# Second cross-attention of a two-layer Flamingo block, computed in the layout of x

## Chip, cores and metric

One core of one Trainium2 chip runs the whole program in one launch. The metric is the device time of that launch in microseconds (us).

## What is computed

x has 32 batches of 64 channels by 512 positions, flattened to 2048 rows (batch, channel) by 512 columns. The layers are: a cross-attention with projections, a stream mixer with Sinkhorn scaling, the cross-attention of this case, and a mixture of experts. Cut to the part that the change touches:

```python
def _L1_xattn_ref(q, k, v):          # q = layernorm(x) over the 512 columns
    B, C, N = q.shape                # 32, 64, 512
    H, dh = 8, C // 8                # 8 heads of 8 channels
    qh = q.transpose(0, 2, 1).reshape(B, N, H, dh)
    kh = k.transpose(0, 2, 1).reshape(B, N, H, dh)
    vh = v.transpose(0, 2, 1).reshape(B, N, H, dh)
    qh = softmax(qh, axis=3)         # over the 8 channels of a head
    kh = softmax(kh, axis=1)
    kvs = einsum('bnhd,bnhe->bhde', kh, vh)
    out = einsum('bnhd,bhde->bnhe', qh, kvs)
    return out.transpose(0, 2, 3, 1).reshape(B, C, N)
...
x = x + tanh(g_xattn[1]) * _L1_xattn_ref(layernorm(x), ctx, ctx)
```

## The kernel before, in words

x stays in SBUF as x_all, 16 tiles of 128 rows (two batches of 64 channels) by 512 columns. The program is a chain of blocks; each block gives every engine its own instruction list, and a barrier of all engines stands between two blocks. The block of this case starts at line 1336 (the part of PE), after the stream mixer's last row statistics, and is followed by the block of the experts. The key-value matrices kv1_all (one 128 x 128 block-diagonal matrix a tile) have been made in the first stage already, and the row mean and variance mv and the inverse deviation rstd at the end of the mixer's block.

Order within the block is written by hand: staged() (line 766 on) gives each engine a list of (step, lag). In slot s the engine issues each step of its list, in the list's order, for tile s minus the lag. Eight slots are written out, slots 8 to 15 are four turns of a hardware loop of two slots each (helper lines 780 and 192), and the last ones are written out again. Buffers are double (place is the parity of the tile), semaphores say when a buffer may be read or written: at_least(engine, semaphore, k - 1) makes a step wait until tile k - 2 has passed the named step.

Before the change a tile goes this way. ACT normalises it into y2c (line 1370). PE turns its four 128 x 128 parts with transposes (line 1343), so that the 8 channels of a head lie side by side along the free axis of a PSUM bank. DVE takes the maximum of each group of 8 (line 1431) and subtracts it (line 1436). ACT takes the exponential e2 (line 1376). POOL adds halves and then quarters of each group (lines 1396 and 1403), DVE adds the last two (line 1441) and takes the reciprocal rc2 (line 1446), and POOL multiplies e2 by it, spread over the group, into p2 (line 1409). PE turns p2 back (line 1351), ACT copies it out of PSUM (line 1381), PE multiplies it by the tile's key-value matrix kvf (line 1359; POOL has copied kvf at line 1390), and DVE adds tanh(g) times the product to x_all (line 1425). Then DVE takes the row statistics of the new tile (helper lines 800, 805 and 809). After the last tile DVE makes rstd for the next block (helper lines 196 to 207).

The lists that set the order of issue:

```python
staged(nc.tensor, ((back, 3), (turn, 0), (product, 3)), DEPTH)
staged(nc.scalar, ((norm, 0), (copy, 3), (exps, 1)), DEPTH)
staged(nc.gpsimd, ((probs, 2), (halve, 1), (quarter, 1), (keys_values, 2)), DEPTH)
staged(nc.vector, ((sums_, 2), (row_maxima, 1), (inverse, 2), (shift, 1), (update, 4), (rows.second, 5),
                   (rows.first, 4), (rows.third, 5)), DEPTH, own, 2 * 3)
```

Of the kernel before, what the change touches and what calls it, by code (L numbers as in the profile page):

```python
# [55 lines left out]
def flamingo_program(nc, x, ctx_kv, wq, wk, wv, wo, bo, rms_gain, gates, w24, base24, sig_gate, w_branch,  # L56
# [4 lines left out]
    ROWS, N = x.shape  # L61
# [24 lines left out]
    with ctx:  # L86
# [3 lines left out]
        def sem(name):  # L90
            return ctx.enter_context(nc.semaphore(name))
# [1223 lines left out]
        with ExitStack() as R:  # L1315
# [3 lines left out]
            NG = N // DH1  # L1319
            y2c, q2, e2, p2, qT = (rc(n, [P, 2, N]) for n in ("y2c", "q2", "e2", "p2", "qT"))  # L1320
            offset = rc("offset", [P, T])
            half_sums, quarter_sums = rc("half_sums", [P, 2, NG, DH1 // 2]), rc("quarter_sums", [P, 2, NG, DH1 // 4])
            mx2, su2, rc2 = (rc(n, [P, 2, NG]) for n in ("mx2", "su2", "rc2"))
            kvf = rc("kvf", [P, 2, P])
            names = ("c2_y", "c2_yT", "c2_sub", "c2_exp", "c2_rcp", "c2_p", "c2_pT", "c2_qT", "c2_o", "c2_kv", "c2_x")
            y_rdy, y_trn, sub_rdy, exp_rdy, rcp_rdy, p_rdy, p_trn, qT_rdy, o_rdy, kvf_rdy, x_rdy = (sem(n) for n in names)
            offset_ready, halved, quartered = Again(mt_done, 1), Again(ct_done, T), Again(ct_copied, T)
            DEPTH = 5

            def grouped(z):  # L1330
                return z.rearrange("p (g d) -> p g d", d=DH1)

            def spread_g(v):
                return v.unsqueeze(2).broadcast_to([P, NG, DH1])

            with nc.Block() as block:
                @block.tensor
                def _(pe):
                    def turn(k, place):
                        at_least(pe, y_rdy, k + 1)  # L1340
                        at_least(pe, sub_rdy, k - 1)
                        for c in range(NC):
                            last = nc.tensor.transpose(psum[place][:, c * P:(c + 1) * P],
                                                       y2c[:, place, c * P:(c + 1) * P], ident)
                        last.then_inc(y_trn, 1)

                    def back(k, place):
                        at_least(pe, p_rdy, k + 1)
                        at_least(pe, qT_rdy, k - 1)
                        for c in range(NC):  # L1350
                            last = nc.tensor.transpose(psum[2 + place][:, c * P:(c + 1) * P],
                                                       p2[:, place, c * P:(c + 1) * P], ident)
                        last.then_inc(p_trn, 1)
# [933 lines left out]
```

## Time and profile before

| | |
|---|---|
| median of 3 runs | 1522.35 us (1519.39 to 1527.14) |
| the profiled execution's own time | 1520.37 us |
| its span, first to last instruction | 1518.4 us |
| mean granted TensorE clock | 0.88 |
| busy over the whole span | PE 1193.6, DVE 1017.2, ACT 765.9, POOL 733.9 us |
| first instruction of the block to the next block's first | 859.03 to 934.83 us |

The profile is of one execution; 2.0 us of its time lie around the span. The busy sums cover several stages with different limits; what the block of this case is limited by is read within its own 76 us. PE is TensorE's matmuls and PEld its weight loads, DVE is VectorE, ACT ScalarE, POOL GpSimd. PEclk is the granted clock: 1.0 is 2.4 GHz and 0.5 is 1.2 GHz. A matmul of f32 with 512 columns shows as two records on PE. A name such as y2c<-x_all is output<-input; bank is PSUM. L192, L780 and L196 to L207 are helper lines that many places share.

### The profile page before, as it was taken

The numbers are of one execution on the slowest core, as the hardware profiler recorded it, in microseconds if no ns is written. First come the engines' busy times: TensorE is split into PE (matmuls) and PEld (weight loads), VectorE is DVE, ScalarE is ACT, GpSimd is POOL, SyncE is SP. The second block draws the span as 40 slices with busy tenths as digits, with TensorE's granted clock in tenths as the row PEclk, the third lists the DMA queues.
The fourth block names the chain that finished last, engine by engine and source line by source line (L and its number), as shares of the span: only waits on it lengthen the run. The fifth ranks groups of instructions, "written<-read, shape, count | busy, mean of one in ns | idle before, by whom it ended". The sixth has DMA issues, their size and how long they took to land. (4 is left out here: it accounts for less than half of the span.)

```text
span 1518.4 us, 29972 instructions
## 1 busy us (share of the span) xinstructions
PE 1193.6 (79%) x8231; PEld 932.5 (61%) x8231; DVE 1017.2 (67%) x2648; ACT 765.9 (50%) x1833; POOL 733.9 (48%) x735
## 2 busy tenths in 40 slices
PE   4689999999999977600059665687999999989997
PEld 3466666666666666600059623455887888877885
DVE  7988888888788748699977687885433333333338
ACT  4678778777788732277745342111333333333331
POOL 3688788887888830000046362001355554544540
PEclk8999999999999986555579896557999999999998
DMA  7355445554455421240000003205669798999977
GB/s 248 119 169 161 131 152 165 167 161 143 140 161 167 149 79 62 81 155 0 0 1 0 0 1 123 74 2 205 167 115 266 165 230 262 276 263 273 274 161 277
DMA packets 92026, 218.06 MB, mean 144 GB/s; under 512 B 15200, under 2 KB 15456, under 8 KB 87328
## 3 DMA queue, kind: packets, MB, share of 16 engines
q1 hardware_dynamic: 73440, 172.17, 33.1%
q0 software_dynamic: 18496, 44.78, 15.0%
q8 instruction: 46, 0.75, 0.2%
q14 instruction: 44, 0.36, 0.1%
HBM read 125.29 MB, written 91.62 MB: 143 GB/s over the span
## 5 line engine op out<-in xcount | busy, mean ns | idle before, releaser
L1686 POOL DMA_INDIRECT xg<-normed,token_of x79 | 77.6, 982 | 236.1 <-DVE slot_weight L2149 114.7
L2130 DVE TENSOR_TENSOR xt_lo<-bank,xt_hi 128x512 fp32r<-128x512 f32 x89 | 61.6, 692 | 176.1 <-ACT xt_hi L1937 176.1
L1693 POOL DMA_INDIRECT routed<-out_sb,comb x79 | 125.4, 1588 | 74.6 <-DMA routed<-out_sb,comb 54.4
L595 POOL TENSOR_TENSOR folded<-eq 128x256 f32<-128x256 f32 x128 | 118.1, 923 | 87.6 <-ACT eq L554 87.2
L1803 PE MATMUL bank<-ring_hi,xt_hi 128*128 (+1 forms) x356 | 149.3, 419 | 10.4 <-SPq L1623 8.5
L1803 PE MATMUL bank<-ring_hi,xt_lo 128*128 (+1 forms) x356 | 141.9, 398 | 0.0
L1803 PE MATMUL bank<-ring_lo,xt_hi 128*128 (+1 forms) x356 | 140.7, 395 | 0.0
L1919 ACT ACTIVATE silu<-bank 128x256 f32<-128x256 f32 x95 | 36.6, 385 | 197.3 <-PE bank L1803 197.3
L601 POOL TENSOR_TENSOR pq_sb<-eq,rq 128x512 f32<-128x512 f32 x128 | 135.2, 1057 | 0.0
L687 DVE TENSOR_REDUCE nmax<-bank 128x1 f32<-128x512 f32 x128 | 88.1, 688 | 64.3 <-PE bank L445 61.9
L1221 PE MATMUL bank<-pre,y 128*128 128x128 f32 x128 | 17.9, 285 | 142.3 <-DVE y L1280 142.3
L616 POOL TENSOR_TENSOR piece_lo<-piece,piece_hi 128x512 fp32r<-128x512 f32 x96 | 122.9, 1280 | 7.7
L543 ACT ACTIVATE ek<-bank,nmax 128x512 f32<-128x512 f32 x128 | 88.1, 688 | 66.0 <-DVE nmax L687 64.8
L1932 ACT ACTIVATE out_sb<-bank,slot_weight 128x512 f32<-128x512 f32 x79 | 54.4, 688 | 115.1 <-DMA routed<-out_sb,comb 62.1
L2118 DVE TENSOR_TENSOR zs<-silu,bank 128x256 f32<-128x256 f32 x95 | 39.9, 420 | 107.5 <-ACT silu L1919 106.9
L457 PE MATMUL bank<-cst,pq_sb 128*128 128x128 f32 x512 | 83.4, 286 | 27.6 <-issue 26.3
L1221 PEld LDWEIGHTS bank<-pre,y 128*128 128x128 f32 x128 | 16.4, 200 | 142.5 <-DVE y L1280 142.5
L1241 POOL TENSOR_TENSOR pre<-cst,pp 128x512 f32<-128x512 f32 x16 | 16.8, 1050 | 163.5 <-SPq L1211 138.4
L536 ACT ACTIVATE ekT<-bank 128x512 f32<-128x512 f32 x128 | 75.8, 592 | 36.6 <-PE bank L436 36.1
L701 DVE TENSOR_TENSOR qs<-bank,mx 128x512 f32<-128x512 f32 x128 | 88.5, 692 | 5.5
L554 ACT ACTIVATE eq<-qs 128x512 f32<-128x512 f32 x128 | 80.7, 631 | 22.6 <-DVE qs L701 17.1
L436 PE MATMUL bank<-cst,ek 128*128 128x128 f32 x512 | 78.6, 276 | 13.9 <-ACT pT L549 12.9
(346 smaller groups left out, 3511.8 us busy)
## 6 DMA issues: line engine op xcount, KB each, us to landing
ring_hi<-w_hi SPq DMA_DIRECT2D x18, 1536.0 KB, 7.7
ring_lo<-w_lo SPq DMA_DIRECT2D x18, 1536.0 KB, 12.9
w_hi<-piece_hi SPq DMA_DIRECT2D x96, 256.0 KB, 2.1
w_lo<-piece_lo SPq DMA_DIRECT2D x96, 256.0 KB, 2.4
piece<-in_wgu SPq DMA_DIRECT2D x64, 256.0 KB, 3.6
routed<-zeros SPq DMA_DIRECT2D x34, 256.0 KB, 3.1
piece<-in_wd SPq DMA_DIRECT2D x32, 256.0 KB, 3.0
comb<-routed SPq DMA_DIRECT2D x32, 256.0 KB, 4.7
```

The costliest lines, as they stand in the source:

```text
L436: last = nc.tensor.transpose(tr[:, i * P:(i + 1) * P], ek[:, (s - 1) % 2, i * P:(i + 1) * P], ident)
L457: last = nc.tensor.transpose(tr[:, h * P:(h + 1) * P], pq_sb[:, (s - 3) % 4, h * P:(h + 1) * P], ident)
L543: nc.scalar.activation(ek[:, s % 2, :], pk[:, :], ACT.Exp, bias=nmax[:, s:s + 1], accum_out=sk[:, parity, s:s + 1]).then_inc(ek_ready, 1)
L554: nc.scalar.activation(eq[:, s % 4, :], qs[:, s % 2, :], ACT.Exp).then_inc(eq_ready, 1)
L595: nc.gpsimd.tensor_tensor(folded[:, (s - 1) % 2, :, :], e[:, :, 0:D // 2], e[:, :, D // 2:D], ALU.add).then_inc(half_summed, 1)
L601: nc.gpsimd.tensor_tensor(pq_sb[:, k, :].rearrange("p (h d) -> p h d", d=D), eq[:, k, :].rearrange("p (h d) -> p h d", d=D), rq[:, k, :].u ...
L616: nc.gpsimd.tensor_tensor(piece_lo[:, place, :], piece[:, place, :], piece_hi[:, place, :].bitcast(f32), ALU.subtract).then_inc(piece_spli ...
L687: nc.vector.tensor_reduce(nmax[:, s:s + 1], pk[:, :], AX, ALU.max, negate=True).then_inc(kmax_ready, 1)
L701: nc.vector.tensor_tensor(qs[:, s % 2, :].rearrange("p (h d) -> p h d", d=D), logits, mx[:, s % 2, :].unsqueeze(2).broadcast_to([P, HEADS, ...
L1686: G.indirect_dma_start(xg[:, j % 4, :], None, normed, bass.IndirectOffsetOnAxis(index, 0)).then_inc(xg_loaded[j % 4], 16)
L1693: G.indirect_dma_start(routed[a % 2], bass.IndirectOffsetOnAxis(row_to[:, a:a + 1], 0), out_sb[:, a % 3, :], None, compute_op=ALU.add).the ...
L1803: last = nc.tensor.matmul(gu_bank[n % 2][:, :].rearrange("p (r m i) -> p r m i", r=1, m=2), v[:, c, :], w[:, :, :, c, :], start=(c == 0 an ...
```

## The change

The tile keeps the layout of x: rows are channels, columns are positions. ACT takes exp(rstd * x + offset) straight from x_all, with no maximum subtracted (a layer-normalised row of 512 values is bounded by the root of 512, and exp of it stays within f32). The sum over the 8 channels of a head runs over partitions: PE multiplies by kv_mask, a constant 128 x 128 matrix with 16 blocks of 8 x 8 ones on its diagonal, which leaves each head's sum in all 8 of its rows. ACT takes the logarithm of the bank and the exponential of its negative. POOL multiplies e2 by that inverse element by element into p2, and PE multiplies p2 by kvf as before. A table load for the set that holds both exp and log is written at the head of ACT's part. DVE keeps the update and the row statistics. The lags are shorter.

```diff
--- before.py
+++ after.py
@@ -1316,71 +1316,52 @@
             def rc(name, shape):
                 return R.enter_context(nc.sbuf_tensor(name, shape, f32))
 
-            NG = N // DH1
-            y2c, q2, e2, p2, qT = (rc(n, [P, 2, N]) for n in ("y2c", "q2", "e2", "p2", "qT"))
+            e2, inv, logs2, p2 = (rc(n, [P, 2, N]) for n in ("e2", "inv", "logs2", "p2"))
             offset = rc("offset", [P, T])
-            half_sums, quarter_sums = rc("half_sums", [P, 2, NG, DH1 // 2]), rc("quarter_sums", [P, 2, NG, DH1 // 4])
-            mx2, su2, rc2 = (rc(n, [P, 2, NG]) for n in ("mx2", "su2", "rc2"))
             kvf = rc("kvf", [P, 2, P])
-            names = ("c2_y", "c2_yT", "c2_sub", "c2_exp", "c2_rcp", "c2_p", "c2_pT", "c2_qT", "c2_o", "c2_kv", "c2_x")
-            y_rdy, y_trn, sub_rdy, exp_rdy, rcp_rdy, p_rdy, p_trn, qT_rdy, o_rdy, kvf_rdy, x_rdy = (sem(n) for n in names)
-            offset_ready, halved, quartered = Again(mt_done, 1), Again(ct_done, T), Again(ct_copied, T)
+            names = ("c2_exp", "c2_sum", "c2_log", "c2_inv", "c2_p", "c2_o", "c2_kv", "c2_x")
+            exp_rdy, sum_rdy, log_rdy, inv_rdy, p_rdy, o_rdy, kvf_rdy, x_rdy = (sem(n) for n in names)
+            offset_ready = Again(mt_done, 1)
             DEPTH = 5
-
-            def grouped(z):
-                return z.rearrange("p (g d) -> p g d", d=DH1)
-
-            def spread_g(v):
-                return v.unsqueeze(2).broadcast_to([P, NG, DH1])
 
             with nc.Block() as block:
                 @block.tensor
                 def _(pe):
-                    def turn(k, place):
-                        at_least(pe, y_rdy, k + 1)
-                        at_least(pe, sub_rdy, k - 1)
-                        for c in range(NC):
-                            last = nc.tensor.transpose(psum[place][:, c * P:(c + 1) * P],
-                                                       y2c[:, place, c * P:(c + 1) * P], ident)
-                        last.then_inc(y_trn, 1)
-
-                    def back(k, place):
+                    def group_sums(k, place):
+                        at_least(pe, exp_rdy, k + 1)
+                        at_least(pe, log_rdy, k - 1)
+                        nc.tensor.matmul(psum[place][:, :], kv_mask, e2[:, place, :], start=True, stop=True).then_inc(sum_rdy, 1)
+
+                    def product(k, place):
                         at_least(pe, p_rdy, k + 1)
-                        at_least(pe, qT_rdy, k - 1)
-                        for c in range(NC):
-                            last = nc.tensor.transpose(psum[2 + place][:, c * P:(c + 1) * P],
-                                                       p2[:, place, c * P:(c + 1) * P], ident)
-                        last.then_inc(p_trn, 1)
-
-                    def product(k, place):
-                        at_least(pe, qT_rdy, k + 1)
                         at_least(pe, kvf_rdy, k + 1)
                         at_least(pe, x_rdy, k - 1)
-                        nc.tensor.matmul(psum[4 + place][:, :], kvf[:, place, :], qT[:, place, :],
+                        nc.tensor.matmul(psum[4 + place][:, :], kvf[:, place, :], p2[:, place, :],
                                          start=True, stop=True).then_inc(o_rdy, 1)
 
-                    staged(nc.tensor, ((back, 3), (turn, 0), (product, 3)), DEPTH)
+                    staged(nc.tensor, ((group_sums, 0), (product, 2)), DEPTH)
 
                 @block.scalar
                 def _(act):
+                    nc.scalar.preload_act_table_set("natural_log_exp_and_others")
                     at_least(act, offset_ready, 1)
 
-                    def norm(k, place):
-                        at_least(act, y_trn, k - 1)
-                        nc.scalar.activation(y2c[:, place, :], at(x_all, k), ACT.Identity, bias=at(offset, k),
-                                             scale=at(rstd, k)).then_inc(y_rdy, 1)
-
                     def exps(k, place):
-                        at_least(act, sub_rdy, k + 1)
                         at_least(act, p_rdy, k - 1)
-                        nc.scalar.activation(e2[:, place, :], q2[:, place, :], ACT.Exp).then_inc(exp_rdy, 1)
-
-                    def copy(k, place):
-                        at_least(act, p_trn, k + 1)
-                        at_least(act, o_rdy, k - 1)
-                        nc.scalar.activation(qT[:, place, :], psum[2 + place][:, :], ACT.Copy).then_inc(qT_rdy, 1)
-
-                    staged(nc.scalar, ((norm, 0), (copy, 3), (exps, 1)), DEPTH)
+                        nc.scalar.activation(e2[:, place, :], at(x_all, k), ACT.Exp, bias=at(offset, k),
+                                             scale=at(rstd, k)).then_inc(exp_rdy, 1)
+
+                    def logarithms(k, place):
+                        at_least(act, sum_rdy, k + 1)
+                        at_least(act, inv_rdy, k - 1)
+                        nc.scalar.activation(logs2[:, place, :], psum[place][:, :], ACT.Ln).then_inc(log_rdy, 1)
+
+                    def inverses(k, place):
+                        at_least(act, log_rdy, k + 1)
+                        at_least(act, p_rdy, k - 1)
+                        nc.scalar.activation(inv[:, place, :], logs2[:, place, :], ACT.Exp, scale=-1.0).then_inc(inv_rdy, 1)
+
+                    staged(nc.scalar, ((logarithms, 1), (exps, 0), (inverses, 1)), DEPTH)
 
                 @block.gpsimd
                 def _(pool):
@@ -1389,32 +1370,17 @@
                         nc.gpsimd.sem_inc(passed)
                         nc.gpsimd.tensor_copy(kvf[:, place, :], at(kv1_all, k)).then_inc(kvf_rdy, 1)
 
-                    def halve(k, place):
+                    def probs(k, place):
+                        at_least(pool, inv_rdy, k + 1)
                         at_least(pool, exp_rdy, k + 1)
-                        at_least(pool, quartered, k - 1)
-                        e = grouped(e2[:, place, :])
-                        nc.gpsimd.tensor_tensor(half_sums[:, place, :, :], e[:, :, 0:DH1 // 2], e[:, :, DH1 // 2:DH1],
-                                                ALU.add).then_inc(halved.semaphore, 1)
-
-                    def quarter(k, place):
-                        at_least(pool, halved, k + 1)
-                        at_least(pool, rcp_rdy, k - 1)
-                        h = half_sums[:, place, :, :]
-                        nc.gpsimd.tensor_tensor(quarter_sums[:, place, :, :], h[:, :, 0:DH1 // 4], h[:, :, DH1 // 4:DH1 // 2],
-                                                ALU.add).then_inc(quartered.semaphore, 1)
-
-                    def probs(k, place):
-                        at_least(pool, rcp_rdy, k + 1)
-                        at_least(pool, p_trn, k - 1)
-                        nc.gpsimd.tensor_tensor(grouped(p2[:, place, :]), grouped(e2[:, place, :]),
-                                                spread_g(rc2[:, place, :]), ALU.mult).then_inc(p_rdy, 1)
-
-                    staged(nc.gpsimd, ((probs, 2), (halve, 1), (quarter, 1), (keys_values, 2)), DEPTH)
+                        at_least(pool, o_rdy, k - 1)
+                        nc.gpsimd.tensor_tensor(p2[:, place, :], e2[:, place, :], inv[:, place, :], ALU.mult).then_inc(p_rdy, 1)
+
+                    staged(nc.gpsimd, ((probs, 1), (keys_values, 1)), DEPTH)
 
                 @block.vector
                 def _(dve):
                     V = nc.vector
-                    maxima, totals = [], []
                     rows = RowStats("c2", x_rdy)
 
                     V.scalar_tensor_tensor(out=offset[:, :], in0=mv[:, :, 0], scalar=-1.0, in1=rstd[:, :],
@@ -1426,28 +1392,7 @@
                                                scalar=tanh_g[:, 1:2], in1=at(x_all, k),
                                                op0=ALU.mult, op1=ALU.add).then_inc(x_rdy, 1)
 
-                    def row_maxima(k, place):
-                        at_least(dve, y_trn, k + 1)
-                        maxima.append(own.mark(V.tensor_reduce(mx2[:, place, :], grouped(psum[place][:, :]), AX, ALU.max)))
-
-                    def shift(k, place):
-                        own.wait(maxima.pop())
-                        at_least(dve, exp_rdy, k - 1)
-                        V.tensor_tensor(grouped(q2[:, place, :]), grouped(psum[place][:, :]), spread_g(mx2[:, place, :]),
-                                        ALU.subtract).then_inc(sub_rdy, 1)
-
-                    def sums_(k, place):
-                        at_least(dve, quartered, k + 1)
-                        totals.append(own.mark(V.reduce_sum(su2[:, place, :], quarter_sums[:, place, :, :], axis=AX)))
-
-                    def inverse(k, place):
-                        own.wait(totals.pop())
-                        at_least(dve, p_rdy, k - 1)
-                        V.reciprocal(rc2[:, place, :], su2[:, place, :]).then_inc(rcp_rdy, 1)
-
-                    staged(nc.vector, ((sums_, 2), (row_maxima, 1), (inverse, 2), (shift, 1), (update, 4), (rows.second, 5),
-                                       (rows.first, 4), (rows.third, 5)),
-                           DEPTH, own, 2 * 3)
+                    staged(nc.vector, ((rows.second, 4), (update, 3), (rows.third, 4), (rows.first, 3)), DEPTH, own, 2)
                     own.wait()
                     ln_rstd(own)
```

The first instructions of ACT in the block, before. Each row is a program line, an operation, output<-input and what it waits for (c2_sub is DVE's shift, c2_yT PE's transposes, c2_pT the transposes back, c2_p POOL's product p, mt_done DVE's offset).

```order
L1364 UNCONDITIONAL_BRANCH [waits barrier_Pool_Activation_PE_DVE_SP_release]
L1370 ACTIVATE y2c<-x_all,offset,rstd 128x512 [waits mt_done]
L1370 ACTIVATE y2c<-x_all,offset,rstd 128x512
L1376 ACTIVATE e<-q 128x512 [waits c2_sub]
L1370 ACTIVATE y2c<-x_all,offset,rstd 128x512 [waits c2_yT]
L1376 ACTIVATE e<-q 128x512 [waits c2_sub]
L1370 ACTIVATE y2c<-x_all,offset,rstd 128x512 [waits c2_yT]
L1381 ACTIVATE qT<-bank 128x512 [waits c2_pT]
```

The same place of ACT now (c2_sum is PE's product with the ones, c2_log the logarithm, c2_p POOL's product p):

```order
L1344 UNCONDITIONAL_BRANCH [waits barrier_Pool_Activation_PE_DVE_SP_release]
L1346 ACT_TABLE_LOAD
L1351 ACTIVATE e<-x_all,offset,rstd 128x512 [waits mt_done]
L1357 ACTIVATE logs<-bank 128x512 [waits c2_sum]
L1351 ACTIVATE e<-x_all,offset,rstd 128x512
L1362 ACTIVATE inv<-logs 128x512 [waits c2_log]
L1357 ACTIVATE logs<-bank 128x512 [waits c2_sum]
L1351 ACTIVATE e<-x_all,offset,rstd 128x512 [waits c2_p]
L1362 ACTIVATE inv<-logs 128x512 [waits c2_log]
```

A table load stands ahead of the first exponential, the normalisation and the exponential have become one instruction, and from the third tile on the exponential waits for POOL.

POOL from the third tile's product on, before (ct_done is its own halves, ct_copied its own quarters, c2_rcp DVE's reciprocal):

```order
L1409 TENSOR_TENSOR p<-e,rc 128x512 [waits c2_pT,c2_rcp]
L1396 TENSOR_TENSOR half_sums<-e 128x256 [waits ct_copied,c2_exp]
L1403 TENSOR_TENSOR quarter_sums<-half_sums 128x128 [waits c2_rcp,ct_done]
L1390 COPY kvf<-kv_all 128x128 [waits c2_o]
L1409 TENSOR_TENSOR p<-e,rc 128x512 [waits c2_pT,c2_rcp]
```

And POOL now:

```order
L1377 TENSOR_TENSOR p<-e,inv 128x512 [waits c2_exp,c2_inv]
L1371 COPY kvf<-kv_all 128x128
L1377 TENSOR_TENSOR p<-e,inv 128x512 [waits c2_exp,c2_inv]
L1371 COPY kvf<-kv_all 128x128
L1377 TENSOR_TENSOR p<-e,inv 128x512 [waits c2_o,c2_exp,c2_inv]
L1371 COPY kvf<-kv_all 128x128 [waits c2_o]
```

The two partial sums are gone from POOL; the product p waits for ACT in place of DVE and has two full inputs in place of one full and one spread over groups.

## Rows read from the trace of the kernel before

**Rows 1.** Windows: start:end, us, busy us (instructions) of PE, PEld, DVE, ACT, POOL, PEclk, DMA.

```profile
884.00:924.00 40.00, 25.29 (x95) 11.89 (x93) 34.36 (x82) 17.93 (x28) 24.54 (x41) 0.90 0.00 0
```

**Rows 2.** Lines of the stage: shapes, count, busy us, mean ns, idle before.

```profile
L1376 ACT ACTIVATE e<-q 128x512 f32<-128x512 f32 x16 | 10.1, 630 | 29.7 <-DVE q L1436 29.7
L1381 ACT ACTIVATE qT<-bank 128x512 f32<-128x512 f32 x16 | 9.6, 598 | 7.6 <-PE bank L1351 6.9
L1370 ACT ACTIVATE y2c<-x_all,offset,rstd 128x512 f32 x8 | 6.4, 800 | 0.0
L1425 DVE SCALAR_TENSOR_TENSOR x_all<-bank,tanh_g,x_all 128x512 f32 x8 | 5.9, 738 | 0.0
L800 DVE BATCH_NORM_STATS2 stats<-x_all 128x6 f32 x8 | 5.6, 694 | 0.5
```

**Rows 3.** Timeline of one tile's period: start us, us, engine, line.

```profile
899.88 0.29 DVE L1441 TENSOR_REDUCE su<-quarter_sums 128x64 f32<-128x128 f32 x1 [0.56 <-POOL quarter_sums L1403]
900.08 0.68 DVE L1431 TENSOR_REDUCE mx<-bank 128x64 f32<-128x512 f32 x1
900.18 1.10 PE L1359 MATMUL bank<-qT,kvf 128*128 128x512 f32 x2 [0.36 <-ACT qT L1381]
900.68 0.54 DVE L1446 RECIPROCAL rc<-su 128x64 f32<-128x64 f32 x1
901.30 1.07 POOL L1409 TENSOR_TENSOR p<-e,rc 128x512 f32<-128x512 f32 x1 [1.23 <-DVE rc L1446]
902.59 0.73 POOL L1396 TENSOR_TENSOR half_sums<-e 128x256 f32<-128x256 f32 x1 [0.21 <-ACT e L1376]
903.40 0.40 POOL L1403 TENSOR_TENSOR quarter_sums<-half_sums 128x128 f32<-128x128 f32 x1
903.83 0.29 DVE L1441 TENSOR_REDUCE su<-quarter_sums 128x64 f32<-128x128 f32 x1 [0.48 <-POOL quarter_sums L1403]
```

**Rows 4.** Line 1409 on its own: min/median/max ns, first and last start.

```profile
L1409 POOL TENSOR_TENSOR p<-e,rc x16: 1072/1074/1077, 866.1 to 924.6; 128x512 f32<-128x512 f32 x16
```

**Rows 5.** Timeline: the start of the stage, and PE's second group of transposes.

```profile
859.03 0.18 DVE L1420 SCALAR_TENSOR_TENSOR offset<-mv,rstd 128x16 f32<-128x16 f32 x1 [0.53 <-PEq L1211]
859.25 1.52 ACT L1370 ACTIVATE y2c<-x_all,offset,rstd 128x512 f32<-128x512 f32 x2 [9.76 <-DVE offset L1420]
860.11 1.97 PE L1343 MATMUL bank<-cst,y2c 128*128 128x128 f32 x8 [7.14 <-ACT y2c L1370]
...
864.10 1.12 PE L1343 MATMUL bank<-cst,y2c 128*128 128x128 f32 x4 [2.02 <-ACT y2c L1370]
```

**Rows 6.** Timeline: the start of the scaling stage, table load at line 1074.

```profile
635.90 1.28 ACT L1074 ACT_TABLE_LOAD   x1 [1.77 <-PEq L864]
635.94 0.63 DVE L1104 TENSOR_SCALAR zz<-lg 128x256 f32<-128x256 f32 x1 [0.55 <-PEq L864]
```

**Rows 7.** Timeline: the last product and its update.

```profile
927.57 2.07 PE L1359 MATMUL bank<-qT,kvf 128*128 128x512 f32 x2 [0.69 <-ACT qT L1381]
929.68 0.75 DVE L1425 SCALAR_TENSOR_TENSOR x_all<-bank,tanh_g,x_all 128x512 f32<-128x512 f32 x1 [1.96 <-PE bank L1359]
```

**Rows 8.** POOL with two full inputs: lines, line 595 on its own, timeline at 307.

```profile
L842 POOL TENSOR_TENSOR later_a<-later_a 128x512 fp32r<-128x512 f32 x6 | 7.6, 1269 | 0.5
L595 POOL TENSOR_TENSOR folded<-eq x128: 717/738/1186, 23.8 to 537.8; 128x256 f32<-128x256 f32 x128
306.65 1.52 DVE L640 TENSOR_TENSOR sctx<-ct,sctx 64x512 fp32r<-64x512 f32 x1
307.57 1.18 POOL L595 TENSOR_TENSOR folded<-eq 128x256 f32<-128x256 f32 x1
```

**Rows 9.** Windows of 2 us: busy us of each engine, PEclk.

```profile
868.00:870.00 2.00, 2.00 (x7) 1.28 (x6) 1.48 (x4) 0.60 (x1) 0.69 (x4) 0.50 0.00 0
872.00:874.00 2.00, 1.59 (x6) 0.55 (x5) 1.61 (x4) 0.49 (x1) 0.77 (x3) 1.00 0.00 0
924.00:926.00 2.00, 2.00 (x3) 0.72 (x4) 1.93 (x5) 0.00 (x0) 1.31 (x2) 0.50 0.00 0
```

## Prediction

> **What bounds the stage now.** The page gives the whole program; the change touches one block of 76 us (859.0 to 934.8), so I read that block alone, first by windows. DVE is busy 34.4 of the 40 us in its middle, PE 25.3, POOL 24.5 and ACT 17.9, at a granted clock of 0.90 [rows 1]; no DMA moves there (share 0.00). Next the waits. DVE is nearly full but not quite, and the timeline of one period shows what closes the circle [rows 3]: DVE's sum su starts at 899.88, the maximum of the next tile stands between it and the reciprocal at 900.68, POOL's p runs from 901.30 for 1.07, the half and quarter sums of the next tile follow at 902.59 and 903.40, and the next su starts at 903.83, 0.03 behind the quarters. One turn is 3.95 us. It is a ring of DVE and POOL, with DVE filling its share of the time with other rows. Over all tiles p starts from 866.1 to 924.6, 15 intervals of 3.90 [rows 4]; so turns in the hardware loop (8 of 16 tiles) cost some 0.1 more than the written-out ones.
>
> PE and ACT wait in this stage. So taking transposes from PE and copies from ACT gains nothing by itself. What counts is which ring takes the place of this one.
>
> **What goes.** DVE: maximum, shift, sum and reciprocal. What is left is the update, 0.74, the statistics, 0.69 [rows 2], and two short ones of some 0.17 (DVE's offset, as small, takes 0.18 [rows 5]): 1.8 us a tile. DVE leaves the contest. POOL: the half and quarter sums, 1.13. Left are p and the 0.29 copy of kvf. PE: eight transposes a tile; added is one more 512-column product. ACT: the same number of instructions, three.
>
> **What a tile costs each engine now.** I take durations from the nearest rows.
> - The exponential straight from x_all is the normalisation's form (bias and scale by partition, 512 columns): 0.80 [rows 2]. Two in a row take 1.52 [rows 5], so the next one can start 0.72 after it.
> - The logarithm reads PSUM like the copy qT, 0.60; the inverse is like e<-q, 0.63 [rows 2]. With the same overlap of 0.08 they occupy 0.52 and 0.55. ACT: 0.72 + 0.52 + 0.55 = 1.79 us.
> - The product with the ones is like the product with kvf: 1.10 at full clock [rows 3], 2.07 at half [rows 7]. Work on PE overlaps: eight transposes take 1.97 at half clock and four 1.12, so four more add 0.85 and 0.27 is shared [rows 5]. PE: 2 x 1.8 = 3.6 us at half clock, half of that at full.
> - p now has two full inputs. The bounds are 1.07, the old p with one input spread over groups [rows 4], and 1.27, line 842, 512 columns from two full f32 inputs with little else running [rows 8]. I take 1.27, since that row has the new operands. POOL: 1.5 us.
> No engine has more than 1.8 at full clock. The order of the lists, not the sums, sets the pace.
>
> **The rings after the change.** Hand-overs cost 0.03 (quarters to su), 0.04 (PE to DVE) and 0.08 (rc to p) [rows 3, 7].
> - Ring A, ACT and POOL. exp of tile k+2 waits until p of tile k has read its buffer; ACT issues in order, so the inverse of tile k+1 stands behind that exp; p of k+1 waits for the inverse. One turn: 0.03 + 0.72 + 0.63 + 0.08 + 1.27 = 2.73 us (2.53 with p at 1.07).
> - Ring B, ACT and PE. exp of k, 0.80, hand-over 0.07, ones product 1.10, hand-over 0.03, logarithm 0.52, then exp of k+1: 2.52 us at full clock, 3.50 at half.
> So a tile takes 2.73 us at full clock instead of 3.9, and 3.50 while the clock is low (PE's own 3.6 would add 0.1 to two tiles; left out).
>
> **Clock.** It was low before until about 871: 0.50 in 868 to 870 with PE busy 2.00 of 2.00, then 1.00 by 872 [rows 9]. The first tile's work starts after an idle stretch again, and before tile 2 only the ones products run. I take four tiles at half clock. The ends are none and all sixteen. After that PE has the same columns a tile (the transposes it loses and the product it gains are about equal) in 2.73 instead of 3.9 us, so it should hold the clock better than before (0.90).
>
> **The sum, on the profiled execution.**
> - Start. The load was 1.28 us at 1074, starting with the block (635.90, DVE's first at 635.94) [rows 6]. Here it starts at about 859.03 [rows 5], so the first exp starts at 860.35 instead of the 859.25 of y2c: +1.1 us. Nothing hides it: every engine waits for the first exp. The offset of DVE is done under it.
> - exp 0 to 4: 4 x 3.50 = 14.0, at 874.35. exp 4 to 7: 3 x 2.73 = 8.2, at 882.55. exp 7 to 15 in the hardware loop: both engines of ring A have register work between a wait and an instruction there; the old ring paid about 0.1 a tile, I take 0.15: 8 x 2.88 = 23.0, at 905.6.
> - Drain: exp 0.80, 0.07, ones product 1.10, 0.03, logarithm 0.60, 0.03, inverse 0.63, 0.08, p 1.27, kvf copy 0.24, 0.07, product 1.10, 0.04 = 6.1. Last update at 911.7 instead of 929.68 [rows 7].
> - After the update the same 2 us of statistics and the same rstd chain follow. The next block shifts as a whole: nothing of it is issued ahead of the barrier.
> Saved: 929.7 - 911.7 = 18.0 us. 1520.37 would become 1502.4. The median of the runs lies 2.0 above the profiled one, so by it 1522.35 - 18.0 = **1504.3 us**, and I predict 1504.
>
> Costs put at nothing: the kvf copy, since POOL has 1.2 us free in each 2.73 (without that it would add 0.24 to ring A), and the 1.8 us of DVE, which has 0.9 to spare. Late next: POOL's p, and behind it exp.
>
> **A page that speaks against the start.** The load took 1.28 us at its own row, and what ACT could have done in the 0.66 us behind it isn't seen, as it waited for DVE. The Trainium skill, ScalarE: Activation LUTs, What ACT_TABLE_LOAD costs, states a drain of about 1.38 us on top of the 1.28 when the set is switched. By it the sum would be 1.4 later, 1505.7. Here the set that is loaded is the one line 1074 left, and rows 6 don't show a drain.
>
> **Rivals.**
> 1. *The load costs more than its row.* Whatever holds exp after the load holds the whole stage once. Bounds: 0 to the 1.28 of one more load [rows 6]. At 1.28, 1505.6. That is within the forecast's range. Chance 0.07.
> 2. *POOL and DVE contend.* For: line 595 took 0.74 in the median and 1.19 at most, and the long one at 307.57 ran beside a DVE instruction with two SBUF inputs [rows 8]. p with two full inputs could stretch by the same 1.6 to 2.0; ring A is then 3.46, 12 tiles x 0.73 = 8.8 us are lost, 1513. Against: in this block DVE's update has one input in PSUM and the statistics have one input, and the old p kept within 1072 to 1077 beside the same update [rows 4]. The page, GPSIMD Engine Reference of the Trainium skill, section Specifications, names just DVE instructions with two SBUF inputs or in a 2-port mode; the trace agrees (1.18 beside one at 307.57, 1.07 here). Chance 0.05.
> 3. *The clock stays at half.* Ring B at 3.50 (3.65 in the loop) in all tiles: 11 x 0.77 and 1.0 in the drain, 9.5 us lost, 1514, at the border of no change. For: PE was at 0.50 with 2.00 of 2.00 busy at 924 to 926 [rows 9]. Against: at half clock PE would be busy all of the 3.5, and before it rose after 4 us of less. Chance 0.05.
> 4. *Faster than forecast.* p at 1.07 and high clock from the second tile: ring A and B both near 2.53. The clock gives back 0.8 to 1.0 on three tiles and p 0.2 on twelve: 5 us, 1499. Chance 0.13.
> 5. *Slower than before.* The new chain of a tile runs one tile at a time: exp of k+1 in effect waits for p of k, as if there were one buffer. Then a tile costs 0.80 + 0.07 + 1.10 + 0.03 + 0.60 + 0.03 + 0.63 + 0.08 + 1.27 + 0.03 = 4.64 us. From 860.35, 15 x 4.64 + 6.1 ends at 936.1, with four tiles at half clock at 940: 10 us slower, 1533. It decides from 4.2 us a tile, (929.7 - 860.35 - 6.1) / 15. Against: the order of issue shows the second exp with no wait on POOL and the later ones with a wait for the tile two before. Chance 0.03.
>
> Forecast as such (a loop turn of 2.6 to 3.2 us a tile, two to eight slow tiles): 0.67.
>
> **Numbers.** A measurement of this kernel can tell about 0.5%, 7.6 us. Savings above that: the forecast, rivals 1, 2 and 4, and a part of 3: faster 0.93. Same 0.04, slower 0.03. Range: the low end is rival 4 less the 2 by which one execution lies off the median, 1497; the high end reaches to rivals 2 and 3 without holding them whole, 1512. What is left out is the rest of these and rival 5.
>
> **What would show it.** In the new profile: a table load of 1.28 at the head of the block, first exp 1.1 later than 859.25; exp starts 3.5 apart at first and 2.7 to 2.9 later, each right behind the end of a p (ring A) and not of a logarithm (ring B); p at 1.27; DVE busy under 1.9 a tile; the last update some 18 us earlier. Wrong if p takes 1.07 or over 1.4, if exp follows the logarithm at once in full clock, if PEclk stays at 0.5 after the fifth tile, or if the block of the experts takes more than 2 us longer or shorter than before.

## The result

The changed kernel takes 1506.6 us in the median of 4 runs (1499.38 to 1511.75), the one before 1523.3 in the same comparison. The ratio is 0.9887, with a 95% interval of 0.9838 to 0.9936: some 17 us faster. A second comparison with 6 and 11 runs gave 0.9887 again (0.9862 to 0.9912). The forecast was 1504 in 1497 to 1512.

The profiled execution of the changed kernel took 1511.75 us, its span 1509.9. From DVE's offset at 860.79 to the next block's first DVE instruction at 919.05 the block takes 58.3 us; before it took 75.8. So the block saves 17.6 us, and 18.0 were forecast. The span itself is only 8.5 us shorter than the one before, because in this execution the part behind the block took 590.9 us and not 583.5, and the part ahead of it 1.8 us more. The part behind is looked at in the last experiment.

Windows of the changed kernel, as in [rows 1] and [rows 9] (start:end, us, busy us of PE, PEld, DVE, ACT, POOL, PEclk, DMA share, GB/s):

```profile
862.00:870.00 8.00, 4.32 (x5) 1.17 (x6) 0.00 (x0) 4.18 (x8) 1.50 (x2) 0.50 0.00 0
876.00:904.00 28.00, 19.82 (x40) 6.78 (x40) 16.87 (x41) 18.90 (x31) 14.99 (x20) 1.00 0.00 1
870.00:872.00 2.00, 2.00 (x3) 0.97 (x4) 0.00 (x0) 0.35 (x2) 1.49 (x2) 0.50 0.00 0
872.00:874.00 2.00, 2.00 (x3) 0.53 (x3) 0.35 (x1) 1.75 (x3) 0.17 (x1) 0.51 0.00 0
874.00:876.00 2.00, 1.58 (x4) 0.38 (x2) 1.65 (x4) 1.24 (x3) 1.34 (x2) 1.00 0.00 0
```

DVE was busy 34.4 of 40 us; now it is 16.9 of 28. No engine is full. ACT has 18.9 of 28 and PE 19.8. The clock is at 0.50 through the first tiles: PE is busy 4.32 of the 8 us from 862 to 870, then all of the time from 870 to 874. It is at 1.00 by 874, and it stays there through the middle, where before it had 0.90.

The lines of the block, answering to [rows 2] and [rows 4]:

```profile
L1333 PE MATMUL bank<-e,cst 128*128 128x512 f32 x32 | 21.0, 743 | 21.0 <-ACT e L1351 21.0
L1377 POOL TENSOR_TENSOR p<-e,inv 128x512 f32<-128x512 f32 x16 | 20.3, 1266 | 39.2 <-ACT inv L1362 39.2
L1362 ACT ACTIVATE inv<-logs 128x512 f32<-128x512 f32 x16 | 9.8, 615 | 0.0
L1357 ACT ACTIVATE logs<-bank 128x512 f32<-128x512 f32 x16 | 9.6, 597 | 15.4 <-PE bank L1333 15.4
L1351 ACT ACTIVATE e<-x_all,offset,rstd 128x512 f32 x8 | 6.5, 813 | 1.6 <-POOL p L1377 1.3
```

The exponential takes 0.81, the logarithm 0.60, the inverse 0.62, and p with two full inputs 1.27: the row of line 842 was the right end of the two [rows 8]. The start, answering to [rows 5] and [rows 6]:

```profile
860.75 1.28 ACT L1346 ACT_TABLE_LOAD   x1 [9.51 <-PEq L1211]
860.79 0.18 DVE L1386 SCALAR_TENSOR_TENSOR offset<-mv,rstd 128x16 f32<-128x16 f32 x1 [0.53 <-PEq L1211]
862.04 0.81 ACT L1351 ACTIVATE e<-x_all,offset,rstd 128x512 f32<-128x512 f32 x1
862.91 2.08 PE L1333 MATMUL bank<-e,cst 128*128 128x512 f32 x2 [8.19 <-ACT e L1351]
865.02 0.60 ACT L1357 ACTIVATE logs<-bank 128x512 f32<-128x512 f32 x1 [2.17 <-PE bank L1333]
865.51 0.80 ACT L1351 ACTIVATE e<-x_all,offset,rstd 128x512 f32<-128x512 f32 x1
```

The load takes 1.28 and the exponential starts 0.01 behind its end. It starts 1.25 behind the offset; y2c started 0.22 behind it. The first ones product takes 2.08 at half clock. One period at full clock, answering to [rows 3]:

```profile
879.37 1.27 POOL L1377 TENSOR_TENSOR p<-e,inv 128x512 f32<-128x512 f32 x1 [1.21 <-ACT inv L1362]
879.99 0.60 ACT L1357 ACTIVATE logs<-bank 128x512 f32<-128x512 f32 x1 [0.70 <-PE bank L1333]
880.67 0.81 ACT L1351 ACTIVATE e<-x_all,offset,rstd 128x512 f32<-128x512 f32 x1
881.39 0.61 ACT L1362 ACTIVATE inv<-logs 128x512 f32<-128x512 f32 x1
881.54 1.12 PE L1333 MATMUL bank<-e,cst 128*128 128x512 f32 x2 [0.73 <-ACT e L1351]
882.08 1.27 POOL L1377 TENSOR_TENSOR p<-e,inv 128x512 f32<-128x512 f32 x1 [1.21 <-ACT inv L1362]
```

Ring A, the circle of exp, inverse and p, reads off these rows. exp starts at 880.67, just behind p's end at 879.37 + 1.27 = 880.64. The inverse stands behind exp at 881.39, and p waits for it until 882.08. From p to p it is 2.71 us. The logarithm was over by 880.59 and didn't hold exp up. The drain, from the last exponential to the last update:

```profile
906.58 0.81 ACT L1351 ACTIVATE e<-x_all,offset,rstd 128x512 f32 x1 [0.23 <-POOL p L1377]
909.94 1.26 POOL L1377 TENSOR_TENSOR p<-e,inv 128x512 f32<-128x512 f32 x1 [0.46 <-ACT inv L1362]
910.13 1.10 DVE L809 TENSOR_SCALAR mv<-moments 128x2 f32<-128x2 f32 x1
911.14 0.68 DVE L800 BATCH_NORM_STATS2 stats<-x_all 128x6 f32<-128x512 f32 x1
911.54 1.10 PE L1339 MATMUL bank<-p,kvf 128*128 128x512 f32 x2 [0.86 <-POOL kvf L1371]
913.87 0.72 DVE L1391 SCALAR_TENSOR_TENSOR x_all<-bank,tanh_g,x_all 128x512 f32<-128x512 f32 x1
```

The last exp starts at 906.58. DVE's mv<-moments, 128 x 2 elements, takes 1.10 us here in place of 0.16, and it ends with p (909.94 + 1.26 = 911.20). The last update starts at 913.87, 7.3 us behind the last exp, where 6.1 were forecast.

### The profile page after: what moved, and what is told of

Read it like the earlier page. It is cut to its first block and busy times, and to the rows that moved or that the text cites. A ratio compares the mean times of both kernels' runs of the same rounds, so it can differ in the third digit from the quotient of the medians.

```text
span 1509.9 us, 29601 instructions
## 1 busy us (share of the span) xinstructions
PE 1188.1 (79%) x8135; PEld 924.3 (61%) x8135; DVE 990.1 (66%) x2584; ACT 766.8 (51%) x1834; POOL 720.4 (48%) x703
## 5 line engine op out<-in xcount | busy, mean ns | idle before, releaser
L1748 PE MATMUL bank<-ring_hi,xt_hi 128*128 (+1 forms) x356 | 149.9, 421 | 15.3 <-SPq L1568 14.3
L1241 POOL TENSOR_TENSOR pre<-cst,pp 128x512 f32<-128x512 f32 x16 | 16.8, 1050 | 164.3 <-SPq L1211 138.5
```

What stands on the lines that cost most here:

```text
L1748: last = nc.tensor.matmul(gu_bank[n % 2][:, :].rearrange("p (r m i) -> p r m i", r=1, m=2), v[:, c, :], w[:, :, :, c, :], start=(c == 0 an ...
```

## The experiments

Each starts from the changed kernel. The block is always counted from DVE's offset to the next block's first DVE instruction; 58.3 us is the changed kernel's. Single executions differ by some 10 us elsewhere, so the block is what tells small things apart; apart from the medians given, each number of these experiments is from one execution. As a whole the seven kernels that were executed once took 1502.26, 1505.03, 1500.39, 1514.63, 1540.21, 1493.69 and 1489.56 us, in the order in which they follow.

**The table load, moved to where ACT is idle**

```diff
+ (mixer's block, behind ACT's last instruction)
+                    nc.scalar.preload_act_table_set("natural_log_exp_and_others")
...
                 def _(act):
-                    nc.scalar.preload_act_table_set("natural_log_exp_and_others")
                     at_least(act, offset_ready, 1)
```

> The table load moves from the head of this block to the end of ACT's part in the mixer's block, where ACT waits 9.5 us for the barrier. Theory (the load lies on the path, and there is no further cost behind it): the first exponential starts about 0.25 us behind DVE's offset in place of 1.25, and the block (from DVE's offset to the next block's first DVE instruction, 58.3 us with the change) takes 57.3. Rival (the first exponential waits for something else, or the load has a drain behind it that was hidden): no change, or over 2 us less.

Timeline of ACT and DVE in this kernel:

```profile
848.00 1.28 ACT L1274 ACT_TABLE_LOAD   x1
857.53 0.18 DVE L1386 SCALAR_TENSOR_TENSOR offset<-mv,rstd 128x16 f32<-128x16 f32 x1 [0.53 <-PEq L1211]
857.75 0.81 ACT L1351 ACTIVATE e<-x_all,offset,rstd 128x512 f32<-128x512 f32 x1 [8.46 <-DVE offset L1386]
```

The load runs at 848.00 and the first exponential starts 0.22 behind the offset: 1.03 us earlier, as expected. The block takes 57.8, only 0.5 less: here the clock rose within the fourth tile and later in it (exps 3.47, 3.46, 3.46 and 3.38 apart; with the change 3.47, 3.46, 3.46 and 2.83), which took back 0.55. The load is on the path with 1.03 of its 1.28, since without it the offset would be waited for, and with nothing behind it.

**Constant matmuls that keep PE busy ahead of the first tile**

```diff
                     turns(nc.tensor, T // 2, pair)
+                    for _ in range(12):
+                        nc.tensor.matmul(psum[7][:, 0:2 * P], ident, cst[:, 0:2 * P], start=True, stop=True)
...
                 def _(pe):
+                    for _ in range(6):
+                        nc.tensor.matmul(psum[7][:, 0:2 * P], ident, cst[:, 0:2 * P], start=True, stop=True)
```

> Adds work only: 12 matmuls of 256 columns of constants on PE behind its last one in the mixer's block, and 6 at the head of this block, into a bank that nobody reads. Theory (the first three tiles take 3.46 us because PE is at half clock): the clock is at 1.0 when the first tile arrives, exps start 2.5 to 2.7 us apart from the first on, block 56.0 us. Rival (the slow tiles are the filling of the rings, or the clock falls in the gap anyway): exps still 3.46 apart, 58.3.

Windows (PEclk is the third column from the right):

```profile
858.00:860.00 2.00, 2.00 (x11) 1.77 (x10) 0.00 (x0) 1.45 (x2) 0.00 (x0) 1.00 0.00 0
860.00:862.00 2.00, 1.08 (x4) 0.22 (x2) 0.00 (x0) 0.88 (x2) 0.00 (x0) 1.00 0.00 0
862.00:864.00 2.00, 1.12 (x2) 0.30 (x2) 0.00 (x0) 1.30 (x3) 0.99 (x1) 1.00 0.00 0
```

The clock is at 1.00 when the first tile comes. exps start 2.96, 2.70 and 2.71 apart and the block takes 56.2. So it is the half clock, and not the filling of the rings, that makes the first three tiles slow; it costs 2.1 us.

**p on DVE**

```diff
-                        nc.gpsimd.tensor_tensor(p2[:, place, :], e2[:, place, :], inv[:, place, :], ALU.mult)
+                        V.tensor_tensor(p2[:, place, :], e2[:, place, :], inv[:, place, :], ALU.mult)
...
-                    staged(nc.gpsimd, ((probs, 1), (keys_values, 1)), DEPTH)
+                    staged(nc.gpsimd, ((keys_values, 1),), DEPTH)
+                    staged(nc.vector, ((probs, 1), (rows.second, 4), (update, 3), (rows.third, 4), (rows.first, 3)), ...)
```

> The product p = e2 * inv moves from POOL to DVE, first in its list. Theory (the ring of exp, inverse and p sets the 2.71 us a tile, the ring of exp, ones product and logarithm lies at 2.52 right behind it): p takes 0.69, the pace becomes 2.52 to 2.6, and the drain is 0.6 shorter; block 55 to 56 us. Rival 1 (POOL's own load or its port sets the pace): under 2.3 us a tile. Rival 2 (DVE, now at 2.4 us of work, is late): 2.7 or more, no gain.

```profile
882.57 0.80 ACT L1351 ACTIVATE e<-x_all,offset,rstd 128x512 f32 x1
883.27 0.61 ACT L1362 ACTIVATE inv<-logs 128x512 f32<-128x512 f32 x1
884.01 0.69 DVE L1393 TENSOR_TENSOR p<-e,inv 128x512 f32<-128x512 f32 x1 [0.42 <-ACT inv L1362]
884.66 0.60 ACT L1357 ACTIVATE logs<-bank 128x512 f32<-128x512 f32 x1 [0.77 <-PE bank L1333]
885.15 0.80 ACT L1351 ACTIVATE e<-x_all,offset,rstd 128x512 f32 x1
```

p takes 0.69, and exp (885.15) now follows the logarithm (884.66) at once: ring B holds the pace. exps start 2.51 apart, 2.59 in the loop; the block takes 55.5. Both rings stand where their sums put them, 2.73 and 2.52 forecast, 2.71 and 2.51 measured. The drain did not come out as expected: from the last exp to the last update it is 7.9 us, 0.6 longer and not 0.6 shorter. No row of DVE is held up in it. The last updates stand 1.8 apart, which is DVE's own list for a tile:

```profile
906.79 0.72 DVE L1385 SCALAR_TENSOR_TENSOR x_all<-bank,tanh_g,x_all 128x512 f32<-128x512 f32 x1
908.59 0.72 DVE L1385 SCALAR_TENSOR_TENSOR x_all<-bank,tanh_g,x_all 128x512 f32<-128x512 f32 x1
```

**ACT's order of issue alone**

```diff
-                    staged(nc.scalar, ((logarithms, 1), (exps, 0), (inverses, 1)), DEPTH)
+                    staged(nc.scalar, ((logarithms, 1), (inverses, 1), (exps, 0)), DEPTH)
```

> The same work on every engine; ACT's list is logarithm, inverse, exponential in place of logarithm, exponential, inverse. Theory (order of issue on ACT makes the ring): the exponential of the next tile no longer covers the ones product: 0.80 + 0.07 + 1.12 + 0.03 + 0.60 + 0.03 + 0.55 = 3.20 us a tile at full clock, 4.2 at half; block 65 to 67 us. Rival (the pace is a wait on POOL's buffer or an engine's load, whatever the order): 2.7 us a tile, 58.3.

```profile
884.02 0.60 ACT L1357 ACTIVATE logs<-bank 128x512 f32<-128x512 f32 x1 [1.22 <-PE bank L1333]
884.65 0.63 ACT L1362 ACTIVATE inv<-logs 128x512 f32<-128x512 f32 x1
885.18 0.80 ACT L1351 ACTIVATE e<-x_all,offset,rstd 128x512 f32<-128x512 f32 x1
885.36 1.26 POOL L1377 TENSOR_TENSOR p<-e,inv 128x512 f32<-128x512 f32 x1 [1.68 <-ACT inv L1362]
885.55 1.10 DVE L809 TENSOR_SCALAR mv<-moments 128x2 f32<-128x2 f32 x1
887.28 0.60 ACT L1357 ACTIVATE logs<-bank 128x512 f32<-128x512 f32 x1 [1.29 <-PE bank L1333]
```

Logarithm to logarithm 3.26 in the loop and 3.18 outside of it (4.13 at half clock); the block takes 64.9. The rival's 2.7 is out. Not an instruction was added. The pace is set by what stands behind what on ACT. The row at 885.55 is again mv<-moments with 1.10, under p from 885.36 on; in this order it is so in 13 of 16 tiles (0.99 to 1.15), and DVE had the time to spare.

**The reciprocal on DVE again**

```diff
-                    staged(nc.scalar, ((logarithms, 1), (exps, 0), (inverses, 1)), DEPTH)
+                    staged(nc.scalar, ((exps, 0),), DEPTH)
...
+                        V.reciprocal(inv[:, place, :], psum[place][:, :]).then_inc(inv_rdy, 1)
```

> One part of the change undone: DVE takes the reciprocal of the ones product from PSUM, 512 columns, and ACT takes neither logarithm nor inverse. Theory (the pair of exponentials is what keeps DVE out of the ring): the old reciprocal took 0.54 us for 64 columns, over 0.13 fixed some 6.4 ns a column, so 3.3 to 3.5 us here; with 1.8 us of DVE's other work 5.2 us a tile, block 95 us, slower than before (75.8). Rival (the reciprocal has a large fixed part and few ns a column, as other DVE rows do): 0.7 to 1.0 us, 2.7 us a tile or less, block 54 to 58.

```profile
L1388 DVE RECIPROCAL inv<-bank 128x512 f32<-128x512 f32 x16 | 53.3, 3335 | 5.2 <-PE bank L1333 5.2
```

3.34 us for 512 columns against 0.54 for the 64 of before [rows 3]: 6.2 ns a column. From the sixth exp on they start 5.1 to 5.4 us apart, the block takes 92.1, and the whole 1540.21 in one run, against a median of 1519.86 for the kernel before. The layout of x has eight times as many values to invert, since every row holds its head's sum; of the two inverses tried, the layout pays with the one that costs 1.2 us of ACT, which has room for it.

**Four buffers in place of two**

```diff
-            e2, inv, logs2, p2 = (rc(n, [P, 2, N]) for n in ("e2", "inv", "logs2", "p2"))
+            e2, inv, logs2, p2 = (rc(n, [P, NB, N]) for n in ("e2", "inv", "logs2", "p2"))     # NB = 4
...
-                        at_least(act, p_rdy, k - 1)
+                        at_least(act, p_rdy, k + 1 - NB)
...
-                    staged(nc.scalar, ((logarithms, 1), (exps, 0), (inverses, 1)), DEPTH)
+                    unrolled(((exps, 0), (logarithms, 1), (inverses, 1)), DEPTH)
-                    staged(nc.tensor, ((group_sums, 0), (product, 2)), DEPTH)
+                    unrolled(((group_sums, 0), (product, 3)), DEPTH)
```

> Four buffers for e2, inv, logs2, p2, kvf and the banks in place of two, slots all written out (no hardware loop), ACT's list exponential, logarithm, inverse, PE's product one slot later. Theory (the two rings hold the pace, no engine has over 1.9 us of work a tile): both rings open, 1.9 to 2.1 us a tile at full clock, 3.6 at half clock where PE itself is the limit, block 47 to 50 us. Rival (a short DVE row that reads and writes SBUF, mv<-moments, is held up while POOL's p runs, as one was for 1.10 us in the drain): DVE becomes late, 2.4 us or more a tile, block 53 or more.

Timeline of ACT:

```profile
882.02 0.80 ACT L1358 ACTIVATE e<-x_all,offset,rstd 128x512 f32<-128x512 f32 x1
882.72 0.58 ACT L1364 ACTIVATE logs<-bank 128x512 f32<-128x512 f32 x1
883.33 0.63 ACT L1369 ACTIVATE inv<-logs 128x512 f32<-128x512 f32 x1
883.87 0.80 ACT L1358 ACTIVATE e<-x_all,offset,rstd 128x512 f32<-128x512 f32 x1
```

From exp to exp 1.85 us, and ACT has no gap: 0.70 + 0.61 + 0.54. The rings no longer hold the pace, the engines do. ACT is one of them; PE, too, is busy all of the time:

```profile
870.00:890.00 20.00, 20.00 (x44) 7.38 (x44) 15.95 (x38) 19.65 (x33) 16.23 (x23) 1.00 0.00 1
```

Which of the two is the limit isn't told apart. Nor are the parts of this edit: the buffers, the loop that was written out, ACT's new order and the later product on PE came together. The block takes 43.8, under the 47 to 50 expected. One row of DVE was held up:

```profile
894.81 1.24 DVE L809 TENSOR_SCALAR mv<-moments 128x2 f32<-128x2 f32 x1
```

It is the mv<-moments of one tile in the drain, as before; in the steady part that row came between two p and took 0.16. The rival's pace of 2.4 didn't come.

**The same without the small copy on DVE**

```diff
+                        own.mark(V.bn_aggr(mv[:, k, :], stats[:, k % 2, :]))
...
-                    unrolled(((statistics(rows.second), 4), (update, 3), (statistics(rows.third), 4), ...
+                    unrolled(((aggregate, 4), (update, 3), (statistics(rows.first), 3)), DEPTH)
```

> As with four buffers, but the row statistics are aggregated straight into mv, so DVE's small copy mv<-moments is gone. Theory (that copy is held up by POOL's p): 0.2 to 0.9 us a tile less than with four buffers where DVE is late, and no DVE row over 0.76 us in the block. Rival (the 1.10 us row in the drain was an artefact or a wait): the block takes within 0.5 us of the one with four buffers alone.

The block takes 42.3, 1.6 us less than with the copy, and the pace is 1.85 in both. So the gain is in the drain, where the held-up copy stood, and not tile by tile. The distances of the updates there give its parts: with the copy the one across the held-up row is 2.75 and the later ones are 1.80, without it they are 1.72 and 1.69. The hold-up is worth some 0.95, and the copies as such the rest, 0.3 up to the last update and 0.3 behind it.

**All of it**

The four buffers and the direct aggregate, and in the mixer's block:

```diff
                     turns(nc.tensor, T // 2, pair)
+                    for _ in range(12):
+                        nc.tensor.matmul(psum[7][:, 0:2 * P], ident, cst[:, 0:2 * P], start=True, stop=True)
...
                     turns(nc.scalar, T // 2, pair)
+                    nc.scalar.preload_act_table_set("natural_log_exp_and_others")
```

> As the run before, with the table load in the mixer's block and 12 constant matmuls on PE behind the mixer. Theory: 1.0 us less from the load; of the half clock at the start up to 3 us less if the clock is still up when the first tile comes 3 us after the last constant matmul, nothing if it has fallen. Block 43 to 48 us, total 10 to 15 us under the changed kernel's 1506.6, ratio to the kernel before 0.978 to 0.982.

The first exp starts 0.21 behind the offset, the second 0.72 behind the first, the third another 2.47 later and the rest 1.85 apart. The clock is at 1.00 from the first tile to the last, and the block takes 40.3 us. The median of 6 runs is 1487.61, the ratio to the kernel before 0.9782 (0.9757 to 0.9806). This version beats both kernels. The block came out 2.7 us under the range expected. The total is 19 under 1506.6, where 10 to 15 were expected, but the kernel before was 3.4 us faster in this comparison too (1519.86 against 1523.3), which leaves 15.6; the ratio is within its range. The clock stayed up although PE had nothing to do for 1.96 us ahead of the first tile, the number in brackets:

```profile
861.69 0.70 PE L1343 MATMUL bank<-e,cst 128*128 128x512 f32 x1 [1.96 <-ACT e L1360]
```

**The part behind the block**

> The kernel before once more, for its profile. In the first one the part behind this block (from the next block's first DVE instruction to the end) took 583.5 us, with the change 590.9, in the eight other kernels, whose code there is the same, 584.1 to 591.2. Theory (that part varies from execution to execution and the change has no share in it): here it lies anywhere between 583 and 592, and over all profiles of either kernel the means differ by less than 3. Rival (the change lengthens it): 583 to 584 again.

> The changed kernel once more, with rounds. Theory: block 58.3 us again within 0.3, the part behind it anywhere from 583 to 592; the whole some 17 us under the kernel before, ratio 0.987 to 0.990. Rival (the part behind takes 5 us or more of the gain back for good): ratio 0.992 or more, and again about 590 behind the block.

> The kernel before a third time, for its profile: as the first of this call.

The part behind took 583.5, 591.9 and 581.6 us in three executions of the kernel before, and 590.9 and 581.4 in two with the change; the blocks were 75.8, 75.9, 75.1 and 58.3, 58.3. The two means, 585.7 and 586.1, differ by 0.5, which with three and two executions can't exclude a share of some us. The whole program says the same more firmly: its medians are 16.7 and 18.3 us apart in the two comparisons, and the blocks 17.6. In the eight other kernels the part behind took 584.1 to 591.2. Part of the spread is one wait: the first weights product of an expert waits for the loads of its ring. In the changed kernel's first profile, in the kernel before (second profile), and in the changed kernel's second profile (idle before the line at the end, in us):

```profile
L1748 PE MATMUL bank<-ring_hi,xt_hi 128*128 (+1 forms) x356 | 149.9, 421 | 15.3 <-SPq L1568 14.3 <-DVE xt_lo L2075 0.7 <-issue 0.3
```

```profile
L1803 PE MATMUL bank<-ring_hi,xt_hi 128*128 (+1 forms) x356 | 150.0, 421 | 16.2 <-SPq L1623 14.4 <-issue 1.0 <-DVE xt_lo L2130 0.7
```

```profile
L1748 PE MATMUL bank<-ring_hi,xt_hi 128*128 (+1 forms) x356 | 149.2, 419 | 11.6 <-SPq L1568 10.7 <-DVE xt_lo L2075 0.7 <-issue 0.2
```

The wait is 14.3 in the 590.9 case and 14.4 in the 591.9 case, 10.7 in the 581.4 case, and 8.5 and 8.1 in the 583.5 and 581.6 cases of the kernel before. It moves with the execution, in either kernel. The rest of the spread wasn't traced.

## Why the prediction was right

- *Start.* Forecast 1.1 later, measured 1.03. Nothing stood behind the load, and rival 1 is out. The Trainium skill, ScalarE: Activation LUTs, What ACT_TABLE_LOAD costs, states 1.38 us of drain for a switch to a different set; none appeared here, where the set loaded is the one loaded last. The prediction could have ruled out as much behind line 1074's load too: it ended at 637.18 and the next instruction of ACT started at 637.84, 0.66 us later.
- *exps 0 to 4.* Forecast 14.0 (four at 3.50), measured 13.2: three at 3.46 or 3.47, then 2.83. One slow tile too many was assumed.
- *exps 4 to 7.* Forecast 8.2, measured 8.1; ring A at 2.71 with p at 1.27. The order experiment and p on DVE show that it is a ring: one slows the pace without added work, the other moves it to ring B.
- *exps 7 to 15.* Forecast 23.0, measured 23.2; a loop turn costs 0.14 to 0.24 more a tile, 0.15 was taken.
- *Drain.* Forecast 6.1, measured 7.3. This is the term that was mis-sized. It followed the last tile through ACT, PE and POOL and took DVE to be free. DVE wasn't: mv<-moments of tile 12 (tiles are counted from 0) took 1.10 us under p of tile 15, the statistics of tile 13 and the update of tile 14 came late, and the update of tile 15 stood behind them in DVE's list. The updates of tiles 13, 14 and 15 start at 909.47, 912.07 and 913.87, so 2.60 and 1.80 apart. Without the hold-up the first distance would be about 1.8 as well. By this estimate it cost 0.8 of the 1.2, and DVE's own 1.8 us a tile, which the prediction had but put at nothing, the other 0.4. With p on DVE, where nothing was held up, DVE's list alone set the end.
- *Sum.* 0.8 too much at the slow tiles and 1.2 too little in the drain nearly cancel, and that is luck. The block saved 17.6 of 18.0. The kernel before varies as well: in its third execution the block took 75.1, which would make it 16.8.
- *What would make it wrong.* One of the signs did show: the part behind the block, where the experts' block stands, was 7.4 us longer in the profile. It was given as a sign of error and isn't one; that part varies by 10 us in either kernel, and a bound of 2 us was too tight.
- *Rivals.* Contention of POOL and DVE as described is out: p took 1262 to 1277 ns throughout. There is contention, the other way round, on a row that the rival didn't look at: it checked the update and the statistics, and not mv<-moments. The clock at half through the stage is out. One tile at a time is out: exp of k+1 starts before p of k. The faster rival asked for p at 1.07, and it took 1.27.

## What to carry over

When a change frees the engine that looks full, write down the new rings before adding up engines: an in-order engine whose next tile's step waits for a buffer makes everything behind that step wait too. Here no engine was busy for over 2.0 us a tile at full clock and the pace was 2.71; a change of order cost 0.5 us a tile, and two more buffers, with the slots written out and another order of issue, gave back 0.86. Follow the drain through every engine's list, also the one that seems idle.

## What wasn't expected

A DVE row of 128 x 2 f32 elements, SBUF to SBUF, mv<-moments, takes 0.16 us, but 0.77 to 1.24 when it starts while POOL's two-input multiply runs; it ends 0.02 to 0.03 behind that multiply. It was 1.10 in the changed kernel's drain, in 13 of 16 tiles when ACT's order moved it under p, 0.77 to 0.86 in 13 tiles with the reciprocal on DVE, 1.24 once with four buffers, and 0.16 in all of them with p on DVE. POOL's instruction didn't grow. Not every row waits: the aggregation just ahead of it, 128 x 2 from 128 x 6 and SBUF to SBUF as well, kept 0.18 in the 12 tiles in which it started under p, and so did the statistics with 0.69 and the update with 0.75 where they did.

It could have been seen in the profile of before. Under line 842's row, from which the prediction took its 1.27, a DVE row of 128 x 4 takes 1.11 in place of 0.17 and ends 0.02 behind it:

```profile
572.61 1.27 POOL L842 TENSOR_TENSOR later_a<-later_a 128x512 fp32r<-128x512 f32 x1
572.79 1.11 DVE L196 TENSOR_SCALAR rstd<-ln_tmp 128x4 int32<-128x4 int32 x1
```

In all of these DVE's row started second, and it was DVE's that waited. In [rows 8] POOL's row of 307.57 started second, beside DVE's of 306.65, and it was POOL's that took longer. So the rows suggest that the later of the two waits; no run here swapped the order of one pair.

The prediction had this contention as POOL's loss alone. The Trainium skill's GPSIMD Engine Reference, section Specifications, names as its partners DVE instructions in a 2-port mode or with two SBUF inputs, and doesn't say who waits. mv<-moments has one input, so by the page it would be one in a 2-port mode; no trace shows the mode.
